# Attention and convolution sweeps on eight cores: one SyncE transfer for the row maxima, row sums by fours at the end, two tiles' scores before the values, one table ahead of the last reciprocals

## The edit

Four edits. One SyncE transfer of 16 rows stands in place of ScalarE's two of 8, in the same slot. The row sums of image 11 go by two groups of four tiles, both added by VectorE, and those of image 12 by one group of four on VectorE, one pair on GpSimd and two single tiles. The scores of image 12's tiles 6 and 7 are both made in slot 102, before the values product of tiles 4 and 5; the values products of tiles 6 and 7 then stand alone in slots 103 and 104. The last stage of the norm table of images 0 to 10 stands before the last image's reciprocals on VectorE, instead of behind its divisions.

```diff
@@ sum_groups
-    pairs = [(tiles[u:u + 2], VECTOR if u % 4 else POOL) for u in tiles[::2]]
-    return pairs if p < OWN - 1 else pairs[:-1] + [(tiles[-2:-1], NONE), (tiles[-1:], NONE)]
+    if p == OWN - 2:
+        return [(tiles[0:4], VECTOR), (tiles[4:], VECTOR)]
+    return [(tiles[0:4], VECTOR), (tiles[4:-2], POOL), (tiles[-2:-1], NONE), (tiles[-1:], NONE)]
@@ new: which scores a slot makes
+def scored_at(s):
+    p, r = divmod(s, 8)
+    if not live(p):
+        return []
+    last = 2 * len(KEYS[p]) - 1
+    if p == OWN - 1 and r >= last - 1:
+        return [(p, last - 1), (p, last)] if r == last - 1 else []
+    return [(p, r)] if r <= last else []
@@ values_at
+    last = 2 * len(KEYS[OWN - 1]) - 1
+    for u in (last - 1, last):
+        if s == 8 * (OWN - 1) + u + 1:
+            return [(OWN - 1, u)]
     return [divmod(s - 2, 8), divmod(s - 1, 8)] if s % 2 == 0 else []
@@ SyncE, after the stack transfers of the slot
+                i, r = divmod(s, 8)
+                if r == MAX_AT and live(i + 1):
+                    p = i + 1
+                    sp.wait_ge(s_mc, p + 1)
+                    sp.dma_start(qstack[PARTS:ROWS, p % Q_RING, :, :].bitcast(F32)
+                                 .rearrange("p h (k l) -> p (h k) l", l=128),
+                                 max_rows[:, p % 2, :].bitcast(F32)).then_inc(s_mk[p % 2], 16)
@@ ScalarE
-                    at_least(act, s_mk[p % 2], 32 * (p // 2))
+                    at_least(act, s_mk[p % 2], 16 * (p // 2))
                     nc.scalar.activation(max_rows[:, p % 2, :], ps_max, ACT.Copy).then_inc(s_mc, 1)
-                if r == MAX_AT and live(i + 1):
-                    p = i + 1
-                    act.wait_ge(s_mc, p + 1)
-                    for part in range(2):
-                        act.dma_start(
-                            qstack[PARTS + part:PARTS + part + 1, p % Q_RING, :, :].bitcast(F32)
-                            .rearrange("p h (k l) -> p (h k) l", l=128),
-                            max_rows[UNITS * part:UNITS * part + UNITS, p % 2, :].bitcast(F32)
-                        ).then_inc(s_mk[p % 2], 16)
@@ VectorE, after the last slot
             p = OWN - 1
+            norm_tables(Y_TABLE, 3, Y_TABLES[0], stats_y, norm_y)
             dve.wait_ge(s_d, PRODUCTS0[p + 1])
             ...
             for half in range(2):
                 ...
-            norm_tables(Y_TABLE, 3, Y_TABLES[0], stats_y, norm_y)
@@ TensorE, the loop of the slots (scores() holds the body that stood here)
-                        pe.wait_ge(s_mk[i % 2], 32 * (i // 2 + 1))
+                    pe.wait_ge(s_mk[i % 2], 16 * (i // 2 + 1))
                 for half in range(2):
+                    for p, u in scored_at(s)[:1]:
+                        scores(p, u, half)
                     if live(q):
                         row_scores(q, w, half)
+                for p, u in scored_at(s)[1:]:
+                    scores(p, u, 0)
+                    scores(p, u, 1)
```

More of the change, by code:

```diff
@@ L898, in row_scores, with scores @@
                 last.then_inc(s_ms, 1)
+            def scores(p, u, half):
+                n = UNIT0[p] + u
+                j, kt = KEYS[p][u // 2], u % 2
+                bank, emptied = score_bank(2 * n + half)
+                at_least(pe, s_e, emptied)
+                if 2 * n + half == LAST_SCORES:
+                    pe.wait_ge(s_mr, 2 * UNITS * OWN)
+                for k in range(2):
+                    last = mm(bank[:, L * k:L * k + L],
+                              kstack[0:ROWS, PLACE[j], 2 * half + k, 128 * kt:128 * kt + 128],
+                              qstack[0:ROWS, p % Q_RING, 2 * half + k, :], start=True, stop=True)
+                last.then_inc(s_t, 1)
             def max_rows_product(p, s):
@@ L949, in _ @@
                     pe.wait_ge(s_qs[q % Q_RING], 32 * (q // Q_RING + 1))
[L950 to L955, removed]
-                        pe.wait_ge(s_mk[i % 2], 32 * (i // 2 + 1))
-                        pe.wait_ge(s_ones, 1 + max(PLACE[m] + 1 for m in KEYS[i]))
-                    if n == 0:
+                if live(i) and r == 0:
+                    pe.wait_ge(s_mk[i % 2], 16 * (i // 2 + 1))
+                    pe.wait_ge(s_ones, 1 + max(PLACE[m] + 1 for m in KEYS[i]))
+                    if i == 0:
                         pe.wait_ge(s_lo, EARLY - 1)
                 for half in range(2):
[L962 to L971, removed]
+                    for p, u in scored_at(s)[:1]:
+                        scores(p, u, half)
                     if live(q):
                         row_scores(q, w, half)
+                for p, u in scored_at(s)[1:]:
+                    scores(p, u, 0)
+                    scores(p, u, 1)
                 row_sums([product for product in SUM_PRODUCTS.get(s, ()) if product[2] == NONE])
```

## The program it belongs to

```python
def _L0_conv_ref(x, w_in, b_in, w_out, b_out):      # attention over neighbouring images
    q = xt @ wq.T + bq                              # xt: (4, 26, 256, 128), 4 heads of 32
    kv = xt[:, idx]                                 # 3 or 4 neighbour images for each image
    k, v = kv @ wk.T + bk, kv @ wv.T + bv
    scores = einsum('btqhd,btkhd->bthqk', qh, kh) / sqrt(dh)   # absent neighbours masked
    attn = softmax(scores)
    return (einsum('bthqk,btkhd->btqhd', attn, vh) @ w_out.T + b_out)
def _L1_conv_ref(x, w_down, w_up, w_right, w_left): # four sweeps of 15 steps, one after another
    # new = cur + relu(conv1d(prev, w)), 9 taps, along the rows, back, the columns, back
    ...
x = x + _L0_conv_ref(_gn(x), ...)                   # _gn: group norm of each image
x = x + _L1_conv_ref(_gn(x), ...)
```

## Baseline

| | before |
|---|---|
| median of 3 runs | 423.12 us (422.49 to 434.62) |
| profiled execution, its own time | 422.4 us |
| its span, slowest core (all cores) | 420.6 us (413.2 to 420.6) |
| granted TensorE clock, mean of each core | 0.967 to 0.975 |
| PE busy | 388.7 us, 92% |
| DVE busy | 297.1 us, 71% |
| POOL busy | 194.6 us, 46% |
| ACT busy | 151.4 us, 36% |
| PE, DVE, ACT busy from 190 to 220 us | 29.59, 25.66, 16.89 of 30 |
| PE, DVE, ACT busy from 236 to 254 us | 18.00, 10.02, 11.69 of 18 |
| PE, DVE, ACT busy from 254 to 266 us | 8.89, 7.38, 6.97 of 12 |
| PE, DVE, ACT busy from 266 to 420 us | 149.85, 103.79, 6.22 of 154 |

### Its profile

The page is one execution under the profiler, slowest core; times in us unless marked ns, Lnnn a source line. Parts: engine busy times, 40 slices in busy tenths (PEclk is TensorE's granted clock), DMA queues, the critical chain, the costliest instruction groups (busy, mean ns, idle before and its releaser), DMA issues.

```text
span 420.6 us, 12902 instructions; the slowest of 8 cores (413.2 to 420.6 us)
## 1 busy us (share of the span) xinstructions
PE 388.7 (92%) x5418; PEld 308.9 (73%) x5418; DVE 297.1 (71%) x856; ACT 151.4 (36%) x313; POOL 194.6 (46%) x169
## 2 busy tenths in 40 slices
PE   8956748999999999999999997899999989999997
PEld 4644735776777776767776663799999989999996
DVE  3966552877987877878888665566666666677665
ACT  1860243764665765656645575700000000000000
POOL 8300062687678998959959521022211111114432
PEclk9995697999999999999999999999999999999999
DMA  7899894422423522321300000400000000000112
GB/s 179 226 233 189 197 242 117 126 57 72 126 56 74 126 49 54 102 66 38 101 2 2 2 3 0 171 2 4 4 3 4 3 2 4 3 3 2 44 47 80
DMA packets 16122, 29.64 MB, mean 70 GB/s; under 512 B 2064, under 2 KB 11488, under 8 KB 15936
## 3 DMA queue, kind: packets, MB, share of 16 engines
q1 hardware_dynamic: 15648, 28.71, 26.4%
q10 hardware_dynamic: 416, 0.11, 0.1%
HBM read 18.35 MB, written 10.35 MB: 68 GB/s over the span
## 4 chain that ended last, share of the span: by engine, by line
PE 78%; DVE 9%; DMA 6%; issue 3%; ACT 2%; SPq 1%; ACTq 0%; DVEq 0%
PE ps_t L1071 14%; PE ps_t L968 11%; PE ps_m L1071 11%; PE ps_o L988 11%; PE ps_o L1071 10%; PE ps_m L895 9%; DMA parts_of_k_and_q<-parts 4%; DVE row_max L726 4%; PE ps_o L920 3%; PE ps_o L927 2%; PE ps_o L1002 2%; DMA kstack<-parts_of_k_and_q 2%; ACT probs L610 1%; PE ps_m L968 1%; DVE recip L774 1%
## 5 line engine op out<-in xcount | busy, mean ns | idle before, releaser
L726 DVE TENSOR_REDUCE row_max<-ps_m 128x1 f32<-128x512 f32 x208 | 122.4, 637 | 51.1 <-PE ps_m L895 50.9
L610 ACT ACTIVATE probs<-ps_t 128x512 f32<-128x512 f32 x177 | 96.6, 596 | 61.3 <-PE ps_t L968 59.4
L475 POOL TENSOR_TENSOR sums<-probs 128x1024 f32<-128x1024 f32 x26 | 61.8, 2376 | 82.2 <-ACT probs L610 82.2
L895 PE MATMUL ps_m<-kstack,qstack 96*128 96x256 f32 x384 | 84.6, 306 | 10.2 <-DMA kstack<-parts_of_k_and_q 8.4
L475 POOL TENSOR_TENSOR sums<-sums,probs 128x1024 f32<-128x1024 f32 x36 | 85.5, 2375 | 9.1 <-ACT probs L610 5.0
L968 PE MATMUL ps_t<-qstack,kstack 98*128 98x256 f32 x354 | 79.9, 309 | 8.1 <-issue 6.6
L968 PEld LDWEIGHTS ps_t<-qstack,kstack 98*128 98x128 f32 x354 | 54.9, 191 | 28.3 <-issue 20.1
L895 PEld LDWEIGHTS ps_m<-kstack,qstack 96*128 96x128 f32 x384 | 63.0, 199 | 15.3 <-issue 9.6
L563 POOL COPY state<-before 128x104 f32<-128x104 f32 x44 | 12.1, 274 | 106.6 <-DVE before L859 106.6
L988 PE MATMUL ps_o<-probs,v 128*32 128x256 f32 x768 | 52.6, 391 | 0.0
L1071 PE MATMUL ps_o<-before,w_pairs 128*64 128x91 f32 x960 | 47.7, 241 | 0.0
(11 more groups left out here) (131 smaller groups left out, 438.8 us busy)
## 6 DMA issues: line engine op xcount, KB each, us to landing
parts_of_k_and_q<-parts SPq DMA_DIRECT2D x33, 256.0 KB, 4.4
kstack<-parts_of_k_and_q SPq DMA_DIRECT2D x20, 256.0 KB, 4.8
qstack<-parts_of_k_and_q SPq DMA_DIRECT2D x13, 256.0 KB, 5.3
kstack<-parts_of_k_and_q SPq DMA_DIRECT2D x20, 128.0 KB, 5.7
x_all<-x_dram SPq DMA_DIRECT2D x4, 512.0 KB, 8.6
w_later<-sweep_dram SPq DMA_DIRECT2D x1, 1728.0 KB, 8.1
qstack<-parts_of_k_and_q SPq DMA_DIRECT2D x13, 128.0 KB, 3.5
out_dram<-out_cols SPq DMA_DIRECT2D x3, 416.0 KB, 2.4
```

The source lines that it names most:

```text
L475: engine.tensor_tensor(sums[:, place, :], first, probs[:, tile % P_RING, :], ALU.add).then_inc(s_add[adder], 1)
L610: nc.scalar.activation(probs[:, n % P_RING, 512 * half:512 * half + 512], score_bank(2 * n + half)[0][:, :], ACT.Exp, scale=SCALE).then_in ...
L726: vec.tensor_reduce(row_max[:, p % 2, w, half:half + 1], ps_m[m % M_RING][:, 0:n * L], AX.X, ALU.max).then_inc(s_mr, 1)
L895: last = mm(ps_m[m % M_RING][:, L * k:L * k + L], qstack[0:PARTS, p % Q_RING, h, 128 * qt:128 * qt + 128], kstack[0:PARTS, PLACE[j], h, :] ...
```

## Timing with the edit

Run time went down by 0.81%.

The changed kernel takes 419.94 us (median of 10 runs, 418.35 to 421.86) against 423.85 us for the kernel before in the same comparison (10 runs). The ratio of the means is 0.9919 with a 95% interval from 0.9895 to 0.9943, so 3.4 us less, between 2.4 and 4.4; it leaves out the one slow run, of the kernel before (434.62 us). The two medians lie 3.9 us apart. By the 2% bound that is no difference; it is clear of noise all the same.

A forecast was written before the change was run, and what follows sets the result against it. TensorE was taken to bound the kernel until about 257 us, then a serial VectorE and ScalarE chain to 266 us. Terms 0.9 + 0.7 + 1.1 + 1.5 = 4.2 us gave 418.9 us, range 416.3 to 421.6 us.

The forecast's parts named there:

- which the forecast called untouched: Sweeps behind the VectorE and ScalarE chain of 257 to 266 us: no change expected.
- TensorE busy at 98 to 100% until 257 us: Whole kernel until about 257 us: TensorE taken as the bound.
- Sums by fours: Images 11 and 12: three row-sum products of 0.43 us fewer, 1.3 us; 0.9 us net.
- The 0.4 us taken back: Statistics stages of slots 98 to 101: VectorE's added additions may hold TensorE up, 0.4 us off the gain.
- Last scores ahead: Image 12, tile 7: exponentials no longer end 2.06 us before the reciprocals, TensorE fills the wait; 0.7 us.
- the table moved: Norm table of about 1.05 us leaves the stretch before the last image's output; about 1.1 us gained together with ScalarE freed.
- the 0.4 us forecast: Last image's reciprocals: the moved table needs the square root and delays them by some 0.4 us.
- The mechanism behind the divisions: Eleven normalisations of 3.81 us run beside the divisions; ScalarE is free when the second table's variance is there.
- The transfer, 1.5 us forecast: ScalarE's two issues of max rows, 0.65 us each, go away: 1.2 us at 70.5 us and 0.3 us elsewhere.
- 1.2 us there: At 70.5 us, before the next image's projection: ScalarE's two issues lie on the chain once, 1.2 us gained.
- 0.3 us elsewhere: Places other than 70.5 us, where other work keeps TensorE busy: 0.3 us from removing ScalarE's issues.
- The slow way named in the forecast: SyncE's slot 5 wait holds back slot 6 key stacks; scores 1 us late twelve times: 431 us; doubted, over 2% slower 0.03.

## Afterwards

### Why the prediction came close, and which step of it failed

The forecast was 418.9 us, 4.2 us less than before, by 0.9 us for the sums, 0.7 us for the scores, 1.1 us for the table and 1.5 us for the transfer. Measured were 3.4 us less (ratio 0.9919, interval 0.9895 to 0.9943) and 419.94 us. The total came close in part by chance: the transfer was put too high, and a loss in the sweeps, which the forecast called untouched, was not in it.

**Main cause.** The gain comes from the last two images and the chain to the sweeps: from the copy of the twelfth image's max rows to the start of the sweeps the kernel before takes 42.30 us and the changed one 39.57 us, 2.73 us less (medians of eight cores). The three row-sum products saved by adding tiles by fours give 0.82 us of it, and the two edits of order, the last scores ahead of the values and the table ahead of the reciprocals, 1.91 us. With ScalarE's two transfers put back and the rest of the change kept, that stretch is 39.90 us and the whole kernel still at a ratio of 0.9945 (interval 0.9923 to 0.9966). From the third image's copy to the twelfth's nothing moves (139.43 and 139.45 us). The accounts close: 0.55 us once in the slots behind the second image's copy, 2.73 us in the tail, less 0.42 us in the sweeps, make 2.9 us, inside the measured interval; the start scatters by 7 us between cores and can hold the rest. Where the forecast has TensorE busy at 98 to 100% until 257 us, the trace of the kernel before bears it out only from 70 us on (117.41 of 120 us up to 190 us); in the first 70 us it is busy for 49.97 us.

**Sums by fours, 0.9 us forecast.** Right within the attention. Making the sums by pairs again costs 0.82 us up to the sweeps. The 0.4 us taken back for VectorE's additions between the statistics stages is the 0.40 us for which TensorE's product that averages the statistics waits for VectorE in the changed kernel; by pairs that wait is not there. What was missed is that the sweeps then take 154.98 us instead of 154.53 us, where the forecast had left them untouched, so that the fours are worth 0.4 us in all.

**Last scores ahead (0.7 us) and the table moved (1.1 us).** Together 1.8 us were forecast, and together they are worth 1.91 us: with the transfer and these two edits but sums by pairs the stretch from the twelfth image's copy to the sweeps is 40.39 us, with the transfer alone 42.30 us. How the sum splits depends on the order in which the two are counted, for they help each other. Putting back either one costs 1.2 us (1.17 us for the scores, 1.23 us for the table). The moved table hangs on the last exponential: behind it come ScalarE's table load of 1.28 us, the square root and 1.05 us on VectorE, so that the reciprocals start 2.63 us after it, where the row sums alone had let them start after 2.06 us. With the old order of the scores the table thus delays the reciprocals by 0.57 us; with the new order the row sums themselves need 2.53 us from the last exponential, and the table costs 0.1 us instead of the 0.4 us forecast. Counted in the forecast's order, as an estimate from these stretches: the scores bring the last exponential 1.16 us forward and lose 0.47 us of it before the reciprocals (2.53 less 2.06), which leaves 0.69 us against 0.7 forecast, and the table, put back in a run, 1.23 us against 1.1. The mechanism behind the divisions was read rightly: the eleven normalisations of 3.81 us run beside them, and the second square root no longer waits; with the table put back it waits 0.83 us again (before, it ran at 264.31 us, 0.84 us behind its variance, and not the 0.99 us that the end of the normalisations gives).

**The transfer, 1.5 us forecast: this is the step that failed, by its size.** The forecast counted ScalarE's two issues on the chain at 70.5 us almost in full, "1.2 us there". The stretch from the second image's copy to the third's became 0.55 us shorter, with this edit alone as with all four. This 1.2 us is the term that was mis-sized. The chain of waits had shown the issues because they ended last, not because nothing lay beside them: behind the transposition TensorE had 1.98 us of its own work before the next projection, and the projection had been at 2.48 us. Where a wait on the chain is taken out, the next longest path takes over, and here it was half a microsecond shorter. The "0.3 us elsewhere" was measured as 0.33 us, behind the last image's copy and only beside the other three edits; alone the transfer gives nothing there. The forecast named neither the place nor that condition, so this match is luck. The 0.33 us is also no term to add to the 0.82 and 1.91 us above, which were measured with the transfer in place and hold it: without the transfer the three edits shorten the stretch by 2.40 us, with it by 2.73 us. The Trainium skill's page "DMA: Bandwidth & Descriptors", section "Issuing engines are not separate DMA queues", says that initiating transfers on several engines at once saves only the sequencer's time to initiate them. This case's trace agrees, 0.65 us an issue on ScalarE, and adds that most of it was hidden: 2 x 0.65 us for each of 13 images, 16.9 us in all, gave 0.9 us. How much of it one issue in place of two would have given on ScalarE, no run shows.

**The slow way named in the forecast** was that SyncE's wait for the copy would hold back the key stacks and the max rows of every image. It did not: from the third image's copy to the twelfth's it is 139.45 us against 139.43 us. (A slot takes 1.94 us there, 139.43 us over 72, and not the 1.7 us of the forecast, which only adds to the slack that it counted on.) It did happen where the forecast didn't look, with the first image: its rows are copied at 39.76 us on the slowest core and sent at 50.25 us, behind SyncE's earlier transfers of K and Q parts and the waits before them, and in the mean of the cores the first exponentials start 4.8 us later (56.1 us instead of 51.3). That costs nothing that can be seen. With the first image's transfer given back to ScalarE the exponentials start at 51.3 us and the second image's copy is at 68.2 us instead of 68.0: TensorE stops in front of slot 4 instead (5.82 us on one core, 2.47 us where the rows came late). The two traces before and after by themselves suggested a loss of 1.3 us there; the run showed a wait that had only moved. What TensorE waits for in front of slot 4 is read from the program (the ninth image's keys, which SyncE brings) and not shown.

### What to carry to other kernels

A span on the chain of waits bounds from above what its removal brings at that place; subtract from the time between the two points the work that the next engine has to do there anyway, here 1.98 of 2.48 us. It says nothing of places where the same work lies beside the chain: another edit can bring them onto it, as with the 0.33 us here. When an order of work and a table or a reduction behind it both hang on the last exponential, cost them together: undone one by one they were worth 1.2 us each, together 1.9 us. And where cores run independently, the distance between two fixed instructions, taken over all of them, resolves 0.1 us where the time of the whole kernel resolves 1 us.

### What the runs showed of the hardware

Six more additions on VectorE, three fewer on GpSimd and 24 fewer matmuls ahead of the sweeps made the sweeps 0.45 us longer, though their instructions are the same: two of 60 steps, 25 steps apart, took 2.83 and 2.85 us instead of 2.48 us on each of the eight cores, with VectorE standing 0.41 us before an instruction whose operands were there. All five profiled kernels with the sums by fours have it and all three by pairs don't. Those by pairs have smaller waits that the others lack, 0.09 us in the 22nd step and 0.16 us in the 34th, twelve steps apart. Instruction fetch could do this. The Trainium skill's page "Runtime: NRT & Kernel Launch", section "Instruction fetch mechanics", says that instructions are refilled in blocks of 256 and that the cost of crossing a block is mostly hidden; a boundary shifted by a few instructions into a place where VectorE is on the chain would fit, but no run moved it on purpose, and the cause stays open.

ScalarE's table load between exponentials and square root took 1.28 us, and the next activation started as it ended (252.77 and 254.06 us).

In the start phase the granted clock changes between full speed and half (2.4 and 1.2 GHz). On five of the 64 profiled cores the stretch between the second and third image's copies was 15.2 us, against 13.6 or 14.1 us on the others of the same kernel. On one of them, where the second image's copy starts at 70.0 us, the clock was 0.52 from 63 to 70 us and 0.71 from 70 to 76 us, so it came back only behind the copy; TensorE had been busy for 1.47 us in the 6 us before. On another core of the same run, with the shorter stretch and that copy at 68.3 us, the clock was 0.72 and 1.00, and TensorE had been busy for 0.13 us in the same 6 us. What sets the moment at which the clock comes back stays open.
